# Two normalisations on ScalarE, a one-hot table of its own, and a new order of the pieces

## What was changed

The one-hot table becomes a tensor with a load of its own, ahead of the other constants. For the first two layernorms, both halves, VectorE negates the mean, GpSimd makes `shift = -mean * rstd` behind the power, and ScalarE computes `x * rstd + shift`. The lists of pieces, the PSUM banks and the small filler matmuls on zeros (FILL) are given anew, over the whole kernel. The diff, with the PSUM table left out:

```diff
--- before.py
+++ after.py
@@ -58,6 +58,9 @@
 
     c = {}
     rows = np.arange(P)
+    oh = np.zeros((P, NL))
+    oh[bucket(S - 1 - np.arange(NL)), np.arange(NL)] = 1
+    c["onehot"] = oh
     c["ident"] = np.eye(P)
     c["smask"] = rows[:, None] % (2 * DH) // DH == np.arange(2)[None, :]
     c["minus"] = -1.0 * (rows[:, None] % 32 == np.arange(2 * KT)[None, :])
@@ -66,9 +69,6 @@
         for half in range(2):
             ones[half * S:(half + 1) * S, m, 2 * m + half] = 1
     c["dsum"] = ones.reshape(P, -1)
-    oh = np.zeros((P, NL))
-    oh[bucket(S - 1 - np.arange(NL)), np.arange(NL)] = 1
-    c["onehot"] = oh
     c["first"] = np.tile(np.arange(E, 0, -1)[None, :], (P, 1))
     return {k: np.asarray(v, dtype=np.float32) for k, v in c.items()}
 
@@ -85,16 +85,17 @@
 
 NBANKS = 8
 SQUARE_ON_DVE = {(3, 1)}
+NORMALISED_ON_ACT = {(0, 0), (0, 1), (1, 0), (1, 1)}
 ADDED_ON_DVE = {(0, 1), (1, 1)}
 
 
 HOMES = {}
 for _text in """
...
 """.replace("\n", "|").split("|"):
     if _text.strip():
         _name, *_banks = _text.split()
@@ -102,37 +103,36 @@
             HOMES[_name, _c] = [int(digit) for digit in _digits]
 
 
-FILL = {("sa", 0): 7, ("x0", 0): 1, ("t0", 0): 2, ("q0", 1): 2, ("w0", 1): 2, ("x2", 1): 1, ("r1", 1): 1, ("sr", 0): 1}
+FILL = {("ka0", 0): 2, ("q0", 1): 1, ("f0", 0): 1, ("o0", 0): 2, ("q1", 0): 2, ("m1", 1): 4, ("r1", 1): 1, ("o1", 1): 2}
 
 
 PROGRAMS = {
     "sp": """
-        lx/0 lc/0 ls/0 lk0/0 lq0/0 lx/1 le/0 bl/0 lk1/0 bm/0 lv0/0 bt/0 lr/0 lb/0 lp/0 lf/0 lv1/0 tf/0 tg/0 tu/0
-        tw/0 tx/0 ya/0 yb/0 ya/1 yb/1
+        ls/0 lc/0 lx/0 lk0/0 lq0/0 lx/1 le/0 bl/0 lv0/0 bm/0 bt/0 lk1/0 lv1/0 lb/0 lf/0 lp/0 lr/0 tw/0 tu/0 tx/0
+        tf/0 tg/0 ya/0 yb/0 ya/1 yb/1
     """,
     "pool": """
-        n0a/0 n0a/1 kb0/0 n1a/0 n1a/1 e0/0 kb1/0 e1/0 e0/1 e1/1 n2b/0 n2a/0 n2a/1 ub/0 n2b/1 n3a/0 n3a/1 c2/0
-        c0/0 c1/0 c3/0 c0/1 c2/1 c1/1 yb/0 ya/0
+        n0a/0 n0a/1 kb0/0 n1a/0 e0/0 n1a/1 e1/0 e0/1 e1/1 kb1/0 n2b/0 n2a/0 n2a/1 ub/0 n2b/1 n3a/0 n3a/1 c3/0
+        c1/0 c0/0 c2/0 c2/1 c1/1 c0/1 yb/0 ya/0
     """,
     "act": """
-        x0/0 bl/0 q0/0 x0/1 es/0 k0/0 q0/1 t0/0 z0a/0 z0b/0 et/0 w0/0 t0/1 d0/0 v0/0 we0/0 we1/0 we2/0 z0b/1
-        z0a/1 w0/1 we3/0 x1/0 d0/1 v0/1 sf0/0 g/0 sf1/0 e0/0 x1/1 h/0 e1/0 g/1 sf2/0 sf3/0 e0/1 sp/0 e1/1 h/1
-        tg/0 tf/0 tx/0 x2/0 tw/0 q1/0 x2/1 q1/1 t1/0 z1a/0 z1b/0 t1/1 z1a/1 z1b/1 v1/0 w1/0 w1/1 d1/0 d1/1 v1/1
-        x3/0 l/0 x3/1 c2/0 c0/0 l/1 c1/0 c3/0 c0/1 c2/1 c1/1 c3/1
+        n0b/0 x0/0 n0b/1 q0/0 bl/0 x0/1 k0/0 es/0 et/0 t0/0 q0/1 z0b/0 z0a/0 w0/0 d0/0 v0/0 we0/0 we1/0 we2/0
+        we3/0 t0/1 n1b/0 z0b/1 z0a/1 x1/0 w0/1 sf0/0 sf1/0 g/0 d0/1 v0/1 sf2/0 e0/0 sp/0 e1/0 sf3/0 n1b/1 h/0
+        x1/1 g/1 tx/0 e0/1 e1/1 h/1 tf/0 x2/0 tw/0 q1/0 x2/1 tg/0 t1/0 q1/1 z1a/0 z1b/0 w1/0 d1/0 v1/0 t1/1
+        z1a/1 z1b/1 w1/1 d1/1 v1/1 x3/0 l/0 c3/0 x3/1 c1/0 l/1 c0/0 c2/0 c2/1 c1/1 c0/1 c3/1
     """,
     "dve": """
-        n0a/0 k0/0 sa/0 n0b/0 n0a/1 ka0/0 n0b/1 q0/0 bl/0 m0/0 q0/1 ka1/0 m0/1 a0/0 va0/0 d0/0 g0/0 f0/0 r0/0
-        we0/0 we1/0 o0/0 n1a/0 n1b/0 d0/1 x1/0 r0/1 g/0 o0/1 n1a/1 n1b/1 we2/0 x1/1 we3/0 g/1 b/0 e2/0 sf/0 sp/0
-        e3/0 n2a/0 b/1 e2/1 a1/0 n2b/0 e3/1 n2a/1 n2b/1 g1/0 m1/0 va1/0 m1/1 f1/0 tf/0 tg/0 tx/0 tw/0 d1/0 d1/1
-        r1/0 r1/1 o1/0 n3a/0 o1/1 n3b/0 n3a/1 x3/0 n3b/1 l/0 x3/1 sr/0 c2/0 l/1 c0/0 c1/0 c3/0 c0/1 c2/1 c1/1
-        c3/1 yb/0 ya/0 ya/1 yb/1
+        k0/0 sa/0 n0a/0 n0a/1 ka0/0 bl/0 q0/0 m0/0 a0/0 g0/0 q0/1 va0/0 m0/1 d0/0 f0/0 r0/0 o0/0 n1a/0 ka1/0
+        we0/0 x1/0 we1/0 va1/0 d0/1 g/0 we2/0 r0/1 o0/1 n1a/1 we3/0 x1/1 sp/0 sf/0 g/1 tx/0 a1/0 b/0 e2/0 e3/0
+        n2a/0 b/1 e2/1 n2b/0 e3/1 n2a/1 g1/0 n2b/1 m1/0 tf/0 f1/0 m1/1 d1/0 tw/0 r1/0 tg/0 o1/0 n3a/0 d1/1 n3b/0
+        sr/0 r1/1 x3/0 o1/1 l/0 n3a/1 n3b/1 x3/1 l/1 c3/0 c1/0 c0/0 c2/0 c2/1 c1/1 c0/1 c3/1 yb/0 ya/0 ya/1 yb/1
     """,
     "pe": """
-        sa/0 bl/0 x0/0 ka0/0 q0/0 x0/1 m0/0 q0/1 t0/0 s0/0 z0/0 ka1/0 m0/1 w0/0 va0/0 t0/1 d0/0 g0/0 v0/0 f0/0
-        r0/0 s0/1 z0/1 o0/0 w0/1 d0/1 x1/0 v0/1 r0/1 g/0 ea0/0 o0/1 eb1/0 eb0/0 ea1/0 x1/1 h/0 eb2/0 eb0/1 b/0
-        g/1 ea0/1 ea2/0 ea1/1 ea3/0 eb1/1 eb3/0 h/1 ea2/1 b/1 eb2/1 ea3/1 eb3/1 x2/0 q1/0 g1/0 x2/1 m1/0 q1/1
-        va1/0 t1/0 m1/1 s1/0 z1/0 f1/0 t1/1 s1/1 z1/1 v1/0 w1/0 w1/1 d1/0 v1/1 d1/1 r1/0 r1/1 o1/0 o1/1 x3/0
-        sr/0 l/0 x3/1 c2/0 c0/0 l/1 c1/0 c3/0 c0/1 c2/1 c1/1 c3/1 pa/0 pb/0 yb/0 pa/1 ya/0 ya/1 pb/1 yb/1
+        sa/0 bl/0 ka0/0 x0/0 q0/0 x0/1 m0/0 q0/1 s0/0 t0/0 g0/0 z0/0 va0/0 m0/1 w0/0 v0/0 d0/0 f0/0 r0/0 o0/0
+        t0/1 s0/1 z0/1 ka1/0 x1/0 va1/0 w0/1 v0/1 g/0 d0/1 eb0/0 ea0/0 r0/1 ea1/0 o0/1 h/0 eb1/0 eb2/0 ea2/0
+        x1/1 ea3/0 b/0 g/1 ea0/1 eb0/1 ea1/1 eb1/1 h/1 eb3/0 eb2/1 b/1 ea2/1 ea3/1 eb3/1 x2/0 g1/0 q1/0 m1/0
+        x2/1 q1/1 t1/0 s1/0 z1/0 f1/0 m1/1 w1/0 v1/0 d1/0 t1/1 s1/1 r1/0 z1/1 o1/0 w1/1 v1/1 d1/1 sr/0 r1/1 x3/0
+        o1/1 l/0 c3/0 c1/0 x3/1 c0/0 l/1 c2/0 c2/1 c1/1 c0/1 c3/1 pa/0 pb/0 ya/0 yb/0 pa/1 ya/1 pb/1 yb/1
     """,
 }
 ORDERS = {e: [(w.split("/")[0], int(w.split("/")[1])) for w in text.split()] for e, text in PROGRAMS.items()}
@@ -221,8 +221,8 @@
         bank = [es.enter_context(nc.psum_tensor(f"ps{n}", [P, 512], F32)) for n in range(NBANKS)]
 
 
-        con_s = sb("con_s", [P, CW])
-        c_s = {k: con_s[:, at:at + n] for k, (at, n) in CONSTS.items()}
+        con_s, onehot = sb("con_s", [P, CW - NL]), sb("onehot", [NB, NL])
+        c_s = {k: con_s[:, at - NL:at - NL + n] for k, (at, n) in CONSTS.items() if k != "onehot"}
         ident = c_s["ident"]
         ctx_s = sb("ctx_s", [P, KT, S])
         wq0_s, wk0_s, wkq1_s = sb("wq0_s", [P, KT, D]), sb("wk0_s", [P, KT, D]), sb("wkq1_s", [P, 2 * KT, D])
@@ -247,7 +247,7 @@
         y = xs[0]
         xn = 2 * [sb(f"xn{n}", [P, TT, D]) for n in range(2)]
         st6, mv = [sb(f"st{n}", [P, TT, 6]) for n in range(4)], [sb(f"mv{n}", [P, TT, 2]) for n in range(4)]
-        ve, rstd = [sb(f"ve{n}", [P, TT]) for n in range(4)], [sb(f"rstd{n}", [P, TT]) for n in range(4)]
+        ve, rstd, shift = ([sb(f"{k}{n}", [P, TT]) for n in range(4)] for k in ("ve", "rstd", "shift"))
         neghalf = sb("neghalf", [P, TT])
         xT = 4 * [sb("xT", [P, KT, T])]
         xh, xl = (4 * [sb(f"x{k}", [P, KT, T], F16)] for k in "hl")
@@ -322,15 +322,15 @@
 
             return freed[HOMES[name, c][k]], turn(name, c, k) + 1
 
-        ld_x = [sem(f"ld_x{c}") for c in range(CH)]
+        ld_x, ld_oh = [sem(f"ld_x{c}") for c in range(CH)], sem("ld_oh")
         ld_con, ld_rel, ld_ctx, ld_moe, ld_rt, ld_fc, ld_wp, ld_side = (
             sem("ld_" + n) for n in "con rel ctx moe rt fc wp side".split())
         ld_wq0, ld_wk0, ld_wkq1, ld_wvo = sem("ld_wq0"), sem("ld_wk0"), sem("ld_wkq1"), [sem(f"ld_wvo{l}") for l in range(2)]
         ld_wk, ld_wq = (ld_wk0, ld_wkq1), (ld_wq0, ld_wkq1)
         ld_b = sem("ld_b")
         zeroed, zeros_set, sel_ready = sem("zeroed"), sem("zeros_set"), sem("sel_ready")
-        ln_var, ln_rstd, xn_ready, xh_ready = (
-            [sem(f"{k}{n}") for n in range(4)] for k in ("ln_var", "ln_rstd", "xn_ready", "xh_ready"))
+        ln_var, ln_rstd, xh_ready = ([sem(f"{k}{n}") for n in range(4)] for k in ("ln_var", "ln_rstd", "xh_ready"))
+        xn_ready = [[sem(f"xn_ready{n}{c}") for c in range(CH)] for n in range(4)]
         kraw_ready, kb16_ready, kbs_ready, vb_ready, q32_ready, q16_ready, rdx_ready = (
             [sem(f"{k}{l}") for l in range(2)]
             for k in ("kraw_ready", "kb16_ready", "kbs_ready", "vb_ready", "q32_ready", "q16_ready", "rdx_ready"))
@@ -456,8 +456,11 @@
                 def piece(c):
                     pool.wait_ge(zeroed, 1)
                     pool.wait_ge(ln_var[n], c + 1)
-                    pool.tensor_tensor(rstd[n][:, tiles(c)], ve[n][:, tiles(c)], neghalf[:, tiles(c)],
-                                       ALU.pow).then_inc(ln_rstd[n], 1)
+                    ins = pool.tensor_tensor(rstd[n][:, tiles(c)], ve[n][:, tiles(c)], neghalf[:, tiles(c)], ALU.pow)
+                    if (n, c) in NORMALISED_ON_ACT:
+                        chain.link(ins)
+                        ins = pool.tensor_tensor(shift[n][:, tiles(c)], mv[n][:, tiles(c), 0], rstd[n][:, tiles(c)], ALU.mult)
+                    ins.then_inc(ln_rstd[n], 1)
                 return piece
 
             def masked_keys(l):
@@ -531,7 +534,8 @@
         @block.scalar
         def _(act):
             act.dma_start(rel_s[:], rel).then_inc(ld_rel, 16)
-            act.dma_start(con_s[:], con).then_inc(ld_con, 16)
+            act.dma_start(onehot[:], con[0:NB, 0:NL]).then_inc(ld_oh, 16)
+            act.dma_start(con_s[:], con[:, NL:CW]).then_inc(ld_con, 16)
 
             def tables(c):
 
@@ -552,6 +556,14 @@
                         act.activation(xT[n][:, :, cols(c)], src, ACT.Copy).then_inc(emptied(f"x{n}", c)[0], 1)
                     else:
```

(26 more changed lines are left out.)

## The program it belongs to

```python
# x: (8, 512, 256); ctx: (8, 64, 256); one batch row per core
x = x + xattn0(layernorm(x), ctx)   # 16 heads of 16, bias by relative position (32 buckets x 16 heads)
x = x + moe(layernorm(x))           # router, softmax, best one of 8 experts, 256x256 each
x = x + xattn1(layernorm(x), ctx)   # with biases on q, k, v, o
x = x + ffn(layernorm(x))           # ternary weights 256->1024, relu squared, ternary 1024->256, low-rank side path

def layernorm(x):
    return (x - mean(x)) / sqrt(var(x) + 1e-5)
def xattn0(q, ctx):
    bias = rel_bias[bucket(key - query)]
    return softmax(q @ wq @ (ctx @ wk).T + bias) @ (ctx @ wv) @ wo
```

## The kernel as it stood

| | |
|---|---|
| time, median of 3 | 128.25 us |
| the profiled execution's own time | 128.82 us |
| its span on the slowest core (core 2) | 127.0 us |
| spans of the eight cores | 121.7 to 127.0 us |
| TensorE matmuls / VectorE / ScalarE / GpSimd busy | 104.8 / 78.8 / 65.6 / 41.0 us |

### One profiled run, no edit

One profiled execution on the slowest core, in us unless ns is written; L12 is line 12 of the kernel. 1 busy time (PEld: TensorE's weight loads), 2 busy tenths in 40 slices (PEclk: granted clock), 3 DMA queues, 4 the chain that ended last, 5 costly groups with the idle time before them and its releaser, 6 DMA issues.

```text
span 127.0 us, 2256 instructions; the slowest of 8 cores (121.7 to 127.0 us)
## 1 busy us (share of the span) xinstructions
PE 104.8 (83%) x791; PEld 68.2 (54%) x795; DVE 78.8 (62%) x203; ACT 65.6 (52%) x147; POOL 41.0 (32%) x63
## 2 busy tenths in 40 slices
PE   5459967549999968999999977858997947999990
PEld 2059754423576536554444435636555736888770
DVE  0434584027592647767898896749934876358972
ACT  4002185901590678354799956355666013999600
POOL 8802100000000020159747902000696030588350
PEclk9999999855999999999999999995599999999999
DMA  3999415999991000000000000000089400000004
GB/s 91 220 358 304 139 7 152 136 262 258 363 350 48 0 0 0 0 0 8 0 0 0 0 0 3 3 5 0 16 167 154 81 0 0 5 0 0 0 0 165
DMA packets 9070, 10.46 MB, mean 82 GB/s; under 512 B 6428, under 2 KB 7364, under 8 KB 8676
## 3 DMA queue, kind: packets, MB, share of 16 engines
q1 hardware_dynamic: 8868, 10.09, 30.8%
q10 hardware_dynamic: 192, 0.24, 0.5%
HBM read 8.47 MB, written 0.55 MB: 71 GB/s over the span
## 4 chain that ended last, share of the span: by engine, by line
PE 54%; DVE 13%; DMA 11%; ACT 9%; issue 6%; POOL 2%; SPq 2%; DVEq 0%; POOLq 0%
PE ps L1061 25%; DMA bmax<-bias_lines 6%; DMA vfb_s<-vfb 4%; PE ps L1202 4%; PE ps L1232 3%; PE ps L1245 3%; PE ps L1118 3%; PE ps L1196 2%; ACT prob L689 2%; DVE st L892 2%; DVE mx L862 2%; DVE x L889 2%; PE ps L1312 2%; DVE rl L1018 2%; PE ps L1164 2%
## 5 line engine op out<-in xcount | busy, mean ns | idle before, releaser
L459 POOL TENSOR_TENSOR rstd<-ve,neghalf 128x2 f32<-128x2 f32 x8 | 5.6, 696 | 54.4 <-DVE ve L832 54.4
L862 DVE TENSOR_REDUCE mx<-ps 128x8 bf16<-128x512 f32 x16 | 9.9, 682 | 5.1 <-PE ps L1153 2.8
L584 ACT ACTIVATE prob<-ps 128x512 f32<-128x512 f32 x16 | 8.3, 602 | 7.9 <-PE ps L1215 7.9
L1061 PE MATMUL ps<-ewh,xh 128*128 128x512 f16 x32 | 12.1, 379 | 0.0
L1061 PE MATMUL ps<-ewh,xl 128*128 128x512 f16 x32 | 12.1, 379 | 0.0
L1061 PE MATMUL ps<-ewl,xh 128*128 128x512 f16 x32 | 12.1, 379 | 0.0
L522 POOL TENSOR_TENSOR ew_s<-prob 128x512 f32<-128x512 f32 x7 | 8.4, 1211 | 5.7 <-ACT prob L689 5.6
L1018 DVE TENSOR_TENSOR rl<-ew_s,rh 128x512 f16<-128x512 f32 x8 | 7.8, 1000 | 3.5 <-POOL ew_s L522 3.4
L1118 PE MATMUL ps<-con_s,xn 128*128 128x128 f32 x32 | 5.6, 299 | 2.9 <-DVE xn L839 2.9
L1367 PE MATMUL ps<-xh,tfc 128*128 128x256 f16 x32 | 7.9, 273 | 0.0
L1368 PE MATMUL ps<-xl,tfc 128*128 128x256 f16 x32 | 7.9, 273 | 0.0
(11 more groups left out here) (185 smaller groups left out, 256.0 us busy)
## 6 DMA issues: line engine op xcount, KB each, us to landing
ew_s<-ew SPq DMA_DIRECT2D x1, 2048.0 KB, 11.3
wvo_s<-wvo SPq DMA_DIRECT2D x2, 512.0 KB, 12.6
wp_s<-wp SPq DMA_DIRECT2D x1, 1024.0 KB, 11.8
wfc_s<-wfc SPq DMA_DIRECT2D x1, 1024.0 KB, 13.6
bst<-bias_lines SPq DMA_DIRECT2D x2, 320.0 KB, 10.6
x<-x SPq DMA_DIRECT2D x2, 256.0 KB, 4.3
wkq_s<-wkq SPq DMA_DIRECT2D x1, 512.0 KB, 5.4
out<-x SPq DMA_DIRECT2D x4, 128.0 KB, 1.8
```

The source lines that it names most:

```text
L584: act.activation(prob[l][:].rearrange("p (m r) t -> p m r t", m=KT)[:, :, r, cols(c)], psum(f"s{l}", c, r)[:].rearrange("p (m t) -> p m t" ...
L862: dve.tensor_reduce(dst, src, X, ALU.max).then_inc(emptied(f"m{l}", c, r)[0], 1)
L1061: last = pe.matmul(dst, lhsT, rhs, start=n == 0, stop=n == len(terms) - 1)
```

## Forecast, written ahead of the run

TensorE sets the end but waits until about 48 us on a chain through the bmax load; 128.25 - 1.0 (bmax earlier) - 0.5 (output product) = 126.75, with 0.2 off the gain 126.95 us, range 125.2 to 129.0.

## On the chip

New time over old: 1.018, so slower.

The changed kernel takes 130.44 us, median of 4 runs, against 128.25 us before on the same chip: the ratio is 1.018, interval 1.012 to 1.024. It is slower by 2.2 us, where 126.95 us was forecast. In some executions the cores of one die show a lower clock and the kernel takes some per cent longer, here 139.6 us once; the ratios in this document leave those executions out.

The account below looks back on a forecast made before the run.

Parts of the forecast that it names:

- the order of the lists: Whole chain of waits up to about 48 us: the order of pieces is what counts, not the one-hot table alone.
- the one-hot table frees nothing: Head of the kernel: the table alone gains nothing, as the bias product stands behind the side product, not the constants.
- The first transposes level with before, within half a microsecond: Head: transposes of the normalised x start as before, within half a microsecond, with side weights loaded first, a microsecond earlier.
- The keys product ahead of the transposes: Head, TensorE: moving the 1.80 us keys product from between first transposes and first query product gains about 0.8 us.
- The cast of the bias lines ahead of the query cast: Head, VectorE: casting the lines first gains 0.6 us, of which ScalarE's own copy behind its query copy takes 0.2 back.
- The first output product is done while VectorE works on the maxima: Behind bmax: the first half's 1.99 us output product goes ahead of the second half's scores, gaining another 0.5 us.
- The expert stage is dense and passes the gain on: Expert stage: dense on TensorE, so the gain won before it reaches the end.
- 0.2 us off the gain for later stages: Later stages, also reordered: 0.2 us taken off the gain, moving the forecast from 126.75 to 126.95 us.
- The strongest way to the other side: Head: side weights land no earlier, first transposes slip 3 us, time 129.7 us; slower overall was given 0.22.

## Review

### Why the prediction was wrong

The forecast was faster by 1.3 us, 126.95; the kernel became slower by 2.2 us, 130.44. The main cause is the order of the new lists, and two placements in it above all. One: ScalarE's copy of the second half's maxima stands behind its four expert casts, and TensorE's transposes of these maxima behind the first output product. Put back ahead of them, the ratio to the kernel before falls from 1.018 to 1.0077. Two: the x tile is the fourth load instead of the first. Put back, with VectorE's first statistics in front, the ratio is 1.0135. With both put back it is 1.0015, interval 0.998 to 1.005, as fast as the kernel before. A third delay stays in that kernel, 1.67 us in the expert stage, told below. What makes up for it lies behind the experts: that part is 0.3 us shorter at the same clock, and fewer cores run it at the lower clock (three of eight in the profiled execution, five in that of the kernel before).

Start times and stages below are medians of the eight cores, where no core is named. The forecast looked at the order of the lists first, and that was right. So was that the one-hot table frees nothing: the bias product starts when the side product is through the engine, at 5.22 us, and is not on the chain of waits. Its steps:

- The first transposes level with before, within half a microsecond. This step failed, and it carries the sign of the head. The side weights did land earlier, 3.1 us after their issue instead of 4.97. But the x load, issued at 2.11 instead of 0.74 us, took 5.20 us and landed at 7.31 (slowest core); before, the statistics started at 3.82. The forecast named the load's move from first to fourth and gave it no term in its sum. The first transposes came 1.72 us later. The passes that it did price are short: the shift 0.20 us, ScalarE's normalisation 1.10 us for two tiles where 0.9 had been estimated; the negation, not priced, 0.17.
- The keys product ahead of the transposes, worth 0.8 us. From the first transposes to the first query product it took 1.87 instead of 2.45 us, so 0.58 was won, but behind transposes that were 1.72 late. When x came first again, the normalised x was ready at 7.53 us (core 2) and waited until 9.70 for the keys product. A product moved ahead on an in-order engine is a gain only while its successor's operand is not there.
- The cast of the bias lines ahead of the query cast, worth 0.6 us less 0.2. This came out: from ScalarE's query copy to VectorE's cast of the lines it took 0.79 instead of 1.24 us. Together with the late transposes and a query product that is 0.17 us longer, the cast is 0.85 us late, and the product on `bmax`, the bias for the second half's maxima, 0.95 us late instead of 1.0 early. There was more in this step than the forecast saw. VectorE's cast of the lines waits for ScalarE's copy of the same lines. The new list puts that copy behind the query copy, and VectorE stands idle for it for 5.44 us, with the bias product long done. The kernel before, timeline (start us, us, engine, line, operation, idle before), and the changed kernel:

```profile
11.67 0.19 ACT L544 ACTIVATE lines<-ps 112x32 f32<-112x32 f32 x1
```

```profile
16.60 0.19 ACT L548 ACTIVATE lines<-ps 112x32 f32<-112x32 f32 x1
...
16.90 0.19 DVE L738 CAST lines<-ps 112x32 bf16<-112x32 f32 x1 [5.44 <-ACT lines L548]
```

  With ScalarE's copy in its old place the lines could leave before the query product is done. This was not tried.
- The first output product is done while VectorE works on the maxima, another 0.5 us. This step failed, and it missed most. The product needs the first half's attention output, ready only at 36.3 us, while VectorE was done with the maxima at 31.2. So the product stood ahead of work that could have started, the maxima's transposes. ScalarE's list then added its own delay. The kernel before:

```profile
32.16 0.39 ACT L576 ACTIVATE mT<-ps 128x256 bf16<-128x256 bf16 x1 [0.39 <-PE ps L1178]
```

  and the changed kernel:

```profile
35.17 4.26 ACT L623 ACTIVATE ewh<-ew_s,sc 128x1024 f16<-128x1024 f32 x4
...
38.24 0.27 PE L1193 MATMUL ps<-identb,mx 128*128 128x128 bf16 x2
...
39.34 0.36 ACT L588 ACTIVATE mT<-ps 128x256 bf16<-128x256 bf16 x1
...
39.95 1.15 PE L1211 MATMUL ps<-q,kbs 32*128 32x256 f32 x16 [1.43 <-ACT mT L588]
```

  Without the placement on both engines the copy ran at 31.91 instead of 37.96 us, and everything from the second half's scores (the product on `bst`) to the second attention came 1.8 us earlier. The diff showed it: `t0/1`, the copy of the maxima, stands before the expert casts `we` in the old ScalarE list and behind them in the new. A copy whose input was ready at 38.5 us started at 39.34, as the casts ended. By the Trainium skill, "TensorE: Matmul & The Clock Gate", section on the array's architecture, ScalarE's and VectorE's queues are strictly first in, first out; the trace agrees with it here.
- The expert stage is dense and passes the gain on. It passed the delay on and added 1.67 us of its own, on every core and at full clock (29.19 against 27.52 us from the first expert product to the second attention's first query product). On the slowest core 0.46 us of that is the second half's inverses, now inside the stage, and 0.24 the wait for their operand. Another 0.41 is a wait for ScalarE's normalised x, whose cause the trace shows. With the normalisation gone from its list, VectorE goes on to an expert cast of 1.27 us at once, and GpSimd's power beside it takes 1.58 instead of 0.69 us, on all eight cores; with the normalisation taken back to VectorE in the new lists it took 0.70. The kernel before and the changed kernel:

```profile
53.49 0.69 POOL L459 TENSOR_TENSOR rstd<-ve,neghalf 128x2 f32<-128x2 f32 x1 [8.15 <-DVE ve L832]
```

```profile
59.38 1.27 DVE L826 SCALAR_TENSOR_TENSOR ewl<-ew_s,sc,ewh 128x1024 f16<-128x1024 f32 x1
59.64 1.58 POOL L459 TENSOR_TENSOR rstd<-ve,neghalf 128x2 f32<-128x2 f32 x1 [0.26 <-DVE ve L847]
...
62.27 0.84 PE L1133 MATMUL ps<-con_s,xn 128*128 128x128 f32 x4 [0.41 <-ACT xn L565]
```

  The rest of the 1.67 was not taken apart.
- 0.2 us off the gain for later stages. At the same clock these stages are 0.3 us shorter, 46.4 against 46.7 us from the second attention to the end. Five cores of the kernel before, the slowest among them, took up to 48.3 us there, because their granted clock fell to 1.2 GHz for some microseconds (86 to 92 us in the page of the kernel before). In the changed kernel this happened on no core. The slowest core before spent 48.28 us there, 1.58 more than the cores at full clock. So the measured loss of 2.2 us is smaller than it would be with the same clock in this part of both kernels.

The strongest way to the other side was named as side weights that land no earlier. They did land earlier. The late head came from x instead, so that the warning and the result point the same way is luck.

The normalisation on ScalarE is the smaller part. In the old lists, with the one-hot load, it came with a ratio of 1.006 (1.001 to 1.011): TensorE waited 1.11 and 0.38 us for the second layernorm's x, where it had waited 0.40. In the new lists, taking it back to VectorE made the kernel slower still, 1.029 instead of 1.018: the same instruction took 1.40 us on VectorE while GpSimd was adding the experts' shares, and 0.41 us elsewhere.

What stays open: why the clock falls behind the experts on some cores and not on others; the other 0.56 us of the longer expert stage; what the load of the one-hot table costs by itself; and what ScalarE's copy of the bias lines in its old place would give. The late maxima in the old lists took 134.2 and 135.0 us against 129.3. From the `bmax` product to the experts it took 4.3 us longer on cores at about the same clock (0.87 to 0.90), so most of the loss is not the clock's; why it is so much more than in the new lists was not followed.

### What to carry to other kernels

When a diff reorders fixed lists, find for each moved piece the moment its operands are there and what stands behind it on the same engine: a piece put forward whose operand is late holds up everything behind it. A short copy on the path of the next scores belongs ahead of long casts that nobody waits for yet. Where two engines each have a piece of one job, look at both lists: moving one piece ahead gains little while it waits for the other. And a load moved back in its list needs a term of its own in the sum; read when its first user could start before.

### What the runs showed of the hardware

- A VectorE normalisation of one tile (128x256 f32 from SBUF to SBUF) took 0.41 us alone and 1.40 us beside GpSimd's additions of 1.27 us; ScalarE's took 0.60 us beside the same additions and elsewhere. VectorE's instruction lasted about as long as GpSimd's plus part of its own. The other way round, GpSimd's power of 0.69 us took 1.58 us beside a VectorE cast of 1.27 us that reads two tensors in SBUF, on all eight cores. The Trainium skill, "SBUF — State Buffer", section on the two separate sides, says that VectorE and GpSimd share a pair of SBUF ports as an exclusive lock held for a whole instruction; these numbers agree with it.
- On the slowest core of the changed kernel the first query product took 3.58 us and the next one of the same size 1.89, with the granted clock at 1.00 in both stretches. It is no difference between the two kernels: the first took 3.43 to 3.75 us on the eight cores of the changed one and 2.73 to 3.73 before. What makes the first one slow was not tried.
- The kernel before had a mean granted clock of 0.93 to 0.97 on its cores, the changed one 0.97 to 0.99. The slower kernel had the higher clock. From the second attention to the end, cores whose granted clock stayed at 1.00 took 46.4 to 46.7 us in every kernel here, and cores whose clock fell to 1.2 GHz for a while 47.6 to 48.3. On core 2 of the kernel before, TensorE had been busy for 6.0 of the 8 us ahead of that stretch, and for all 4.0 us from 88 to 92 with the granted clock at 0.50.
